# Row maxima of every attention step from row-tiled pairs over three banks, and one exponential per head

### Which function is being tuned?

```python
# part 1: group norm, a small convolution gate, 8-head attention and two 64-wide attentions
scores = einsum('bhqd,bhkd->bhqk', qh, kh) / sqrt(16)      # 8 heads, 1024 x 1024 each
standard_out = einsum('bhqk,bhkd->bhqd', softmax(scores), vh)
for wqm, wkm, wvm in ((wq0, wk0, wv0), (wq1, wk1, wv1)):   # the "multi" attention
    sc = einsum('bqd,bkd->bqk', msh @ wqm.T, enc @ wkm.T) / sqrt(64)
    parts.append(einsum('bqk,bkd->bqd', softmax(sc), enc @ wvm.T))
# ... feed-forward, group norm, residual
# part 2: t = t + attention(layernorm(t))                  # 8 heads of 16 again
# part 3: t = t + mixture of 8 experts, two for each token
```

### Which lines change?

All 160 blocks of an image's first attention and all 128 of its second are made as pairs of matmuls in different row tiles: 32 rows of the high parts of q and of k, with the other head of each tile masked to zero (`k_even`, and a new `k_odd` = k - `k_even`, which GpSimd makes); the multi attention's pairs go over 64 rows as before. The maxima's banks are three instead of two, and the reduction is one of 512 columns for each block, also where one of 1024 columns took a pair. The scores have three banks instead of four, one exponential of 512 columns per head, and head 3 of a step is computed at the start of the next step. The waits of the blocks on the spreading DMA are dropped, and for family a they wait for `k_even` and `q1_a` instead. The high part of q of family b goes to a buffer of its own (`mrow`).

```diff
-OB = 4
-SM = 5
-MX = 6
+SC_BANKS = 3
+MX = 3
+MX_BANKS = 3
+OB = 6
+SM = 7
...
+            def odd_keys(n):
+                pool.wait_ge(done["k_even"], n)
+                pool.tensor_tensor(k_odd[:, :], parts[:, 0, 0, :], k_even[:, :], ALU.subtract
+                                   ).then_inc(done["k_odd"], 1)
...
-            def max_block(f, j):
+            def max_pair(f, j):
...
-                    pe.wait_ge(spread[0][0], 16 * 2 * PIECES)
+                    pe.wait_ge(done["k_even"], 1 + token)
+                    pe.wait_ge(done["q1_a"], 2)
...
-                if n >= 2:
-                    pe.wait_ge(blocks_used[f], n - 1)
-                slot, tile = slot_of(a, u // 2), u % 2 * NT // 2 + t
-                pe.matmul(ps[:, MX + n % 2, :], qs[0:ROWS, slot, h, tile * P:(tile + 1) * P],
-                          ks[0:ROWS, slot, h, cols(k)], start=True, stop=True).then_inc(blocks_ready[f], 1)
...
+                if n >= 2:
+                    pe.wait_ge(blocks_used[f], n + 2 - MX_BANKS)
+                for i in range(2):
+                    out = ps[:, MX + (n + i) % MX_BANKS, :]
+                    if u == 4:
+                        rows, tile, keys, queries = slice(MD * i, MD * (i + 1)), t, kmh, qmh
+                    else:
+                        rows, tile = slice(32 * (h + i), 32 * (h + i + 1)), u % 2 * NT // 2 + t
+                        keys, queries = (k_even, k_odd)[u // 2], high_part(a, 1)
+                    pe.matmul(out, queries[rows, tile * P:(tile + 1) * P], keys[rows, cols(k)],
+                              start=True, stop=True).then_inc(blocks_ready[f], 1)
...
-            def scores(a, n, pr):
+            def head_scores(a, n, h):
...
+                m = GH * n + h
...
-                if n >= 1:
-                    pe.wait_ge(exp_done[a], 2 * (n - 1) + pr + 1)
+                if m >= SC_BANKS:
+                    pe.wait_ge(exp_done[a], m - SC_BANKS + 1)
...
             def attention_step(a, n, blocks, run):
-                for f, j in blocks[0:1]:
-                    max_block(f, j)
+                if run and n:
+                    head_scores(a, n - 1, 3)
+                for f, j in blocks[0:2:2]:
+                    max_pair(f, j)
                 if run:
-                    scores(a, n, 0)
-                for f, j in blocks[1:2]:
-                    max_block(f, j)
+                    head_scores(a, n, 0)
+                    head_scores(a, n, 1)
+                for f, j in blocks[2:4:2]:
+                    max_pair(f, j)
                 if run:
-                    scores(a, n, 1)
-                for f, j in blocks[2:3]:
-                    max_block(f, j)
-                if run and n:
-                    weigh_values(a, n - 1)
-                for f, j in blocks[3:]:
-                    max_block(f, j)
+                    head_scores(a, n, 2)
+                    if n:
+                        weigh_values(a, n - 1)
+                for f, j in blocks[4::2]:
+                    max_pair(f, j)
...
+            def head_exp(a, n, h):
+                m = GH * n + h
+                act.wait_ge(scores_ready[a], m + 1)
+                act.activation(prob[:, n % 3, h, :], ps[:, SC + m % SC_BANKS, :], ACT.Exp, scale=HD ** -0.5
+                               ).then_inc(exp_done[a], 1)
+
             def exps(a, n):
+                if n:
+                    head_exp(a, n - 1, 3)
                 if n >= 3:
                     act.wait_ge(pv_done[a], n - 2)
-                for pr in range(2):
-                    act.wait_ge(scores_ready[a], 2 * n + pr + 1)
-                    act.activation(prob[:, n % 3, 2 * pr:2 * pr + 2, :], ps[:, SC + 2 * pr:SC + 2 * pr + 2, :], ACT.Exp,
-                                   scale=HD ** -0.5).then_inc(exp_done[a], 1)
+                for h in range(3):
+                    head_exp(a, n, h)
...
             def reduce_block(f, j):
...
-                        dve.wait_ge(blocks_ready[f], n + 2)
-                        dve.tensor_reduce(cells[:, :, t], ps[:, MX:MX + 2, :], AX.X, ALU.max).then_inc(blocks_used[f], 2)
...
+                dve.tensor_reduce(blockmax[:, unit_of(j), cell_of(j), k:k + 1], ps[:, MX + n % MX_BANKS, :], AX.X, ALU.max
+                                  ).then_inc(blocks_used[f], 1)
```

More of the change, by code:

```diff
@@ L111, in blocks_at @@
         return range(0)
-    return range(first + (end - first) * (n - at) // steps, first + (end - first) * (n - at + 1) // steps)
+    pairs = (end - first) // 2
+    return range(first + 2 * (pairs * (n - at) // steps), first + 2 * (pairs * (n - at + 1) // steps))
 def conv_blocks(n):
@@ L236, in build @@
         mrow = sb("mrow", [P, S], BF16)
+        q_high = mrow
         one_b = sb("one_b", [P, P], BF16)
@@ L249, in build @@
         k_even = sb("k_even", [P, S], BF16)
+        k_odd = sb("k_odd", [P, S], BF16)
         rows_x = [prob[:, 0, 2 + k, :] for k in range(2)]
@@ L339, in build @@
             "ln_var_e", "ln_rstd_e", "ln_e", "xe", "gate_diff", "gate_exp", "routes", "tile_e",
-            "b1t", "k_even", "slots", "gates", "gate_t", "gate_k", "weighted", "combined")}
+            "b1t", "k_even", "k_odd", "slots", "gates", "gate_t", "gate_k", "weighted", "combined")}
         warmed = sem("warmed")
@@ L356, in pair_bank, with high_part @@
             return (OB, SM)[h]
+        def high_part(a, i):
+            return q_high[:, :] if (a, i) == (1, 1) else parts[:, i, 0, :]
         def early_banks(d):
             if d < UNDER_EXPERTS:
-                return pair() if d % 2 else ps[:, MX:MX + 2, :]
-            at = (MX, SC, SC + 2)[(d - UNDER_EXPERTS) % 3]
+                return pair() if d % 2 else ps[:, MX + 1:MX + 3, :]
+            at = (MX + 1, SC, SC + 2)[(d - UNDER_EXPERTS) % 3]
             return ps[:, at:at + 2, :]
@@ L438, in spread_parts @@
                 sp.wait_ge(done[f"{'kq'[i]}3_{'ab'[a]}"], 2 if a == 0 else 1)
-                sp.dma_start(parts_dram[a, i], parts[:, i, :, :]).then_inc(parts_out[a][i], 16)
+                if (a, i) == (1, 1):
+                    sp.dma_start(parts_dram[a, i, :, 0, :], high_part(a, i)).then_inc(parts_out[a][i], 16)
+                    sp.dma_start(parts_dram[a, i, :, 1:3, :], parts[:, i, 1:3, :]).then_inc(parts_out[a][i], 16)
+                else:
+                    sp.dma_start(parts_dram[a, i], parts[:, i, :, :]).then_inc(parts_out[a][i], 16)
             def spread_group(a, i, g):
-                sp.wait_ge(parts_out[a][i], 16)
+                sp.wait_ge(parts_out[a][i], 32 if (a, i) == (1, 1) else 16)
                 for run, count in enumerate(RUNS):
@@ L614, in pool_program @@
                 gather_rows()
+            def odd_keys(n):
+                pool.wait_ge(done["k_even"], n)
+                pool.tensor_tensor(k_odd[:, :], parts[:, 0, 0, :], k_even[:, :], ALU.subtract
+                                   ).then_inc(done["k_odd"], 1)
+                pool.wait_ge(done["k_odd"], n)
             if token:
@@ L617, in pool_program @@
                 rstd("ln_rstd_b", NT)
+                odd_keys(1)
                 gather_rows()
@@ L627, in pool_program @@
                                            ALU.subtract).then_inc(done[f"{x}3_a"], 1)
+                if token:
+                    pool.wait_ge(blocks_used["b"], 2 * UNIT)
+                pool.wait_ge(done["k1_a"], 2)
+                pool.tensor_tensor(k_even[:, :], parts[:, 0, 0, :], even[:, :].to_broadcast([P, S]), ALU.mult
+                                   ).then_inc(done["k_even"], 1)
+                pool.wait_ge(done["k_even"], 1 + token)
                 for h in range(2):
@@ L642, in pool_program @@
                         pool.tensor_tensor(dst, dst, shifted(tb), ALU.add).then_inc(done["conv_in"], 1)
+                if token:
+                    pool.wait_ge(blocks_used["b"], HEAD_BLOCKS)
+                pool.wait_ge(done["conv_in"], 6)
+                odd_keys(1 + token)
                 for h in range(2):
@@ L674, in max_block @@
                 if f == "b" and j == B_EARLY:
-                    pe.wait_ge(spread[1][0], 16 * 2 * PIECES)
+                    pe.wait_ge(blocks_used["b"], B_EARLY)
                 if f == "b" and j == 2 * UNIT:
[L677 to L681, removed]
-                if n >= 2:
-                    pe.wait_ge(blocks_used[f], n - 1)
-                slot, tile = slot_of(a, u // 2), u % 2 * NT // 2 + t
-                pe.matmul(ps[:, MX + n % 2, :], qs[0:ROWS, slot, h, tile * P:(tile + 1) * P],
-                          ks[0:ROWS, slot, h, cols(k)], start=True, stop=True).then_inc(blocks_ready[f], 1)
-            def multi_pair(j):
-                _, t, k = block_of(j)
+                    pe.wait_ge(done["k_odd"], 1)
                 if j == HEAD_BLOCKS:
@@ L720, in early_pair @@
                     rows = slice(32 * (h + i), 32 * (h + i + 1))
-                    pe.matmul(early_banks(d)[:, i, :], parts[rows, 1, 0, tile * P:(tile + 1) * P],
```

(38 more changed lines are left out.)

### What did one profiled run look like?

One profiled execution on the slowest core, in us unless ns is written; L12 is line 12 of the kernel. 1 busy time (PEld: TensorE's weight loads), 2 busy tenths in 40 slices (PEclk: granted clock), 3 DMA queues, 4 the chain that ended last, 5 costly groups with the idle time before them and its releaser, 6 DMA issues. The chain is left out here.

```text
span 3518.6 us, 43672 instructions
## 1 busy us (share of the span) xinstructions
PE 2887.2 (82%) x15502; PEld 1193.5 (34%) x15502; DVE 2252.6 (64%) x4177; ACT 1704.1 (48%) x2519; POOL 634.5 (18%) x558
## 2 busy tenths in 40 slices
PE   3789788988889797997889788897979878897955
PEld 1225222262225332262223522253322622234325
DVE  4765867467674777557674766648775676847750
ACT  1355354545455364554555455553645445553523
POOL 3010322013010220103220220102210041202222
PEclk9899799988999799997999899997989989998967
DMA  4015320072103530163101620134300631026314
GB/s 99 1 49 158 64 49 31 26 194 45 26 31 108 120 61 8 44 176 67 29 32 60 167 50 14 38 124 97 61 26 25 179 66 26 32 71 156 61 49 154
DMA packets 171619, 252.93 MB, mean 72 GB/s; under 512 B 26324, under 2 KB 80288, under 8 KB 171216
## 3 DMA queue, kind: packets, MB, share of 16 engines
q1 hardware_dynamic: 162127, 230.65, 26.1%
q0 software_dynamic: 9216, 18.89, 2.1%
HBM read 192.59 MB, written 56.86 MB: 71 GB/s over the span
## 5 line engine op out<-in xcount | busy, mean ns | idle before, releaser
L1278 DVE TENSOR_REDUCE blockmax<-ps 128x1 f32<-128x512 f32 x1656 | 1087.8, 685 | 464.5 <-PE ps L685 454.7
L1105 ACT ACTIVATE prob<-ps 128x1024 f32<-128x1024 f32 x1024 | 997.7, 1021 | 684.5 <-PE ps L861 675.1
L685 PE MATMUL ps<-ks,qs 96*128 96x512 bf16 x1656 | 665.5, 415 | 289.5 <-DVE blockmax L1278 186.7
L861 PE MATMUL ps<-qs,ks 99*128 99x512 bf16 x2048 | 638.1, 401 | 13.3 <-DMA qs<-maxrow_dram 10.3
L685 PEld LDWEIGHTS ps<-ks,qs 96*128 96x128 bf16 x1656 | 161.4, 102 | 978.4 <-DVE blockmax L1278 749.9
L1149 ACT ACTIVATE prob<-ps,b1t 128x128 f32<-128x128 f32 x828 | 235.7, 368 | 183.2 <-PE ps L960 183.2
L578 POOL TENSOR_TENSOR rs<-vn,vec 128x1 f32<-128x1 f32 (+1 forms) x43 | 42.8, 996 | 1519.0 <-DVE vn L1227 1020.4
L861 PEld LDWEIGHTS ps<-qs,ks 99*128 99x128 bf16 x2048 | 199.2, 103 | 280.6 <-issue 88.0
L875 PE MATMUL ps<-prob,va_b 128*32 128x512 f32 x2048 | 287.8, 635 | 0.0
L875 PE MATMUL ps<-prob,va_a 128*32 128x512 f32 x2048 | 285.1, 630 | 0.0
L1289 DVE TENSOR_REDUCE blockmax<-ps 128x2 f32<-128x1024 f32 x224 | 260.6, 1217 | 9.6 <-PE ps L721 6.5
(11 more groups left out here) (225 smaller groups left out, 3345.1 us busy)
## 6 DMA issues: line engine op xcount, KB each, us to landing
shared<-in_w SPq DMA_DIRECT2D x108, 256.0 KB, 3.1
prob<-in_w SPq DMA_DIRECT2D x108, 256.0 KB, 3.6
parts_dram<-parts SPq DMA_DIRECT2D x34, 768.0 KB, 5.5
ks<-parts_dram SPq DMA_DIRECT2D x204, 128.0 KB, 4.6
qs<-parts_dram SPq DMA_DIRECT2D x204, 128.0 KB, 7.2
routed<-in_w SPq DMA_DIRECT2D x90, 256.0 KB, 3.8
xe<-in_w SPq DMA_DIRECT2D x54, 256.0 KB, 3.2
oatt<-in_w SPq DMA_DIRECT2D x54, 256.0 KB, 3.6
```

The source lines that it names most:

```text
L685: pe.matmul(ps[:, MX + n % 2, :], qs[0:ROWS, slot, h, tile * P:(tile + 1) * P], ks[0:ROWS, slot, h, cols(k)], start=True, stop=True).then_ ...
L861: mm = pe.matmul(ps[:, SC + h, :], ks[:, slot_of(a, g), h, t * P:(t + 1) * P], qs[:, slot_of(a, g), h, cols(q)], start=True, stop=True)
L1105: act.activation(prob[:, n % 3, 2 * pr:2 * pr + 2, :], ps[:, SC + 2 * pr:SC + 2 * pr + 2, :], ACT.Exp, scale=HD ** -0.5).then_inc(exp_done ...
L1278: dve.tensor_reduce(blockmax[:, unit_of(j), cell_of(j), k:k + 1], ps[:, MX + n % 2, :], AX.X, ALU.max).then_inc(blocks_used[f], 1)
```

### How long did it take before?

| | before |
|---|---|
| median of 3 runs | 3523.8 us |
| the profiled execution's own time | 3520.42 us |
| span of its trace | 3518.6 us |
| TensorE matmul, busy | 2887.2 us (82%), 15502 matmuls |
| VectorE, busy | 2252.6 us (64%) |
| ScalarE, busy | 1704.1 us (48%) |
| GpSimd, busy | 634.5 us (18%) |
| granted TensorE clock, mean | 0.916 |

### What was predicted before the run?

The prediction took no engine as full and the fixed order of hand-overs between engines as the bound. It summed 70 + 45 + 25 - 10 = 130, rounded down to 125 us, giving 3400 us, range 3300 to 3500.

### Did it help?

New time over old: 1.0282, so slower.

The changed kernel takes 3621.8 us (median) where the kernel before takes 3522.3 us: a ratio of 1.0282, 95% interval 1.0262 to 1.0303. It is slower by 99 us, outside the range of 3300 to 3500 us. Executions that take over 1.5% longer than the fastest of the same kernel count as slow, and medians and ratios leave them out except where all runs are given.

A forecast was written before the change was run, and what follows sets the result against it.

The forecast's parts named there:

- 70 us from plain steps: Steps without small products: fall from 3.26 to about 2.85 us, 0.4 us for some 22 steps per image, 8 images.
- No engine is full in these steps; they hand work to each other in a fixed order: In the steps touched, TensorE, VectorE and ScalarE wait on each other; VectorE stood idle for 455 us, TensorE for 187.
- A block of a pair costs TensorE 0.21 us instead of 0.40: Maxima blocks on TensorE: busy for 0.40 us as a block alone, 0.21 us as a block of a row-tiled pair.
- 25 us from steps with small products: Some 30 steps per image with small products: 0.1 us gained in each, 25 us in all.
- 45 us from the multi attention's pairs: The 128 pairs lose most of their 0.5 us of idle time, less a little for two short reductions: 45 us.
- 10 us lost in the steps without maxima: ScalarE's exponentials grow from 2 x 0.97 to about 4 x 0.57 us per step, not hidden here: some 10 us lost.
- The strongest way to the other side: Value matmuls wait for head 3's late exponential, 0.6 us in 30 steps per image, 145 us; plain steps gain half: about 3590 us.

The follow-up runs named there:

- the score side alone: The changed kernel with its blocks as single 96-row matmuls at the four old places, without k_even and k_odd for them; banks and scores stay changed: 3514.8 us, ratio 0.9967.

### Why was the prediction wrong?

The forecast was 3400 us, a gain of about 125 us from plain steps (those without small products), multi-attention pairs and steps with small products; the kernel became 99 us slower, 3621.8 us.

**The main cause is time that TensorE spends at 1.2 GHz with the 32-row matmuls: 49 us.** The kernel spends 862 us at 1.2 GHz where the kernel before spends 591. With the pairs' matmuls over 96 rows of the spread parts instead (the same two places, and no `k_odd`) it took 3549.9 us with 579 us at 1.2 GHz; the changed kernel with `k_odd` out of the way took 3598.6 us with 795 us. The second, 32-row kernel is longer in the stretches where its time at 1.2 GHz is longer, and TensorE's idle time there is the same, 221 and 228 us. At the start of the second attention (third image) the clock rises 8.4 us after the first score with 96 rows and over 40 us after it with 32. A kernel that issued 32-row blocks singly at the old four places took 4030.7 to 4130.4 us: five steps of the first attention ran at 0.50 with TensorE busy for 32.70 of 32.70 us, and with 96-row blocks at the same places at 1.00.

How the shape does this is not shown. The 32-row blocks also run at 1.00: in that same kernel, through 99.5 us of the second attention. And one stream of 120 matmuls, with 64-row blocks in it, ran in one kernel at 1.00 in six images and at about 0.50 in two (23.10 and 40.50 us). So the shape does not fix the level; with these blocks more of the time is spent at the low one. The 32-row kernels also differ from the 96-row ones in the values (the other head's rows are zero), in GpSimd's work and in the waits on DMA, which were not tried one by one.

The Trainium skill (TensorE: Matmul & The Clock Gate, What's actually happening) says that the gate follows how busy TensorE has been recently. By the busy time of the rows this case does not agree: the same 120 matmuls had TensorE busy for 40.50 of 40.50 us at 0.51 and for 23.10 of 23.10 us at 1.00. The measurement decides; what sets the level stays open.

**The second cause is the order, 35 us, give or take 12.** With 96-row matmuls, two blocks at once at two places of the step took 3549.9 us, one at a time at four places 3514.8 us. The second pair needs a bank that VectorE must empty first, and then a score, the values, a score and any small product stand in front of the next first pair, while VectorE is idle (0.65 us in a plain step). In the second attention's steps 7 to 30, at full clock in all these traces but for 4 us, the kernel before takes 742 us, the one with the score side alone 749, with the two places 766, and the changed kernel 763. So 16 of the 35 us are seen there without the clock; the rest lies where the clock differs as well.

Order and shape act together. With the values moved between the pairs, and the blocks still 32-row pairs, the kernel went from 3621.8 to 3561.9 us and from 862 to 711 us at 1.2 GHz. So the split into 49 and 35 us holds for the way in which the kernels were changed one into the other; another way would divide the loss otherwise.

**The third cause is GpSimd's new `k_odd` under the experts, 23 us.** It ran beside VectorE's subtraction for the third part of k, which took 2.74 us instead of 1.23; the matmuls behind it came later, and the clock fell for 6.8 us (third image). With `k_odd` made later the kernel took 3598.6 us. The Trainium skill (SBUF — State Buffer, SBUF: two separate sides) says that a VectorE operation with two SBUF inputs and a GpSimd operation that reads SBUF lock each other out of a shared port pair for the whole instruction. The trace agrees: the subtraction started at 1175.35, `k_odd` ended at 1174.88 + 2.13 = 1177.01, and 1177.01 + 1.23 = 1178.24 is near the subtraction's end at 1178.09 us.

These three and the score side (three banks and one exponential per head, alone 3514.8 us against 3525.2, so -10 us) add up to 97 of the 99 us, each as the difference of two runs.

The prediction, step by step:

- *What was left out: the clock.* This is the step that failed by the most. The page before showed the clock at 0.916, and the sum was made as if it stayed there; a cost in clock was not among the ways to the other side. It fell to 0.881, 271 us more at 1.2 GHz.
- *70 us from plain steps.* None of it came, and the start of the sum was misread. The 3.26 us taken for a plain step hold a small product (TensorE runs it at 912.33); the step in front of it took 3.15 us. The eight steps of the second attention that have no small product of their own took 201.6 us over the eight images before and 206.2 us after, at full clock: 3.14 us became 3.13, and the 2.84 us of those right behind a small product, already the value forecast, became 3.13 too (two longer ones, 3.39 and 4.17, fell to 3.21 and 3.78). I set the plain step near its four reductions because there were three banks; a pair needs two of them, so the second pair waits for the first.
- *No engine is full in these steps; they hand work to each other in a fixed order.* Right, and it should have led me to walk through the new order.
- *A block of a pair costs TensorE 0.21 us instead of 0.40.* Busy time over count fell as I read it, but busy time is not what the order pays. At full clock two 96-row blocks add up to 0.67 us from the score in front to the score behind, a row-tiled pair to 0.64 us: the change between row tiles and full height costs about 0.1 us each way, and the next weights are then not loaded ahead. TensorE got back 0.03 us per pair.
- *25 us from steps with small products.* None of it came. In the second attention's steps 7 to 19 many went from 3.70 to 4.08 us; with the score side alone they took 3.96.
- *45 us from the multi attention's pairs.* About 20 us came: the first attention's steps 18 to 25, which hold them, took 251 us before and 232 after, at full clock. The stretch around them, steps 7 to 25, is only 7 us shorter, with 56 us more at 1.2 GHz in it.
- *10 us lost in the steps without maxima.* Right: 13 us, 2.40 us per step where four exponentials were hidden less well.
- *The strongest way to the other side: head 3's exponential behind small reads, 3590 us.* The side was right, and that the measured time lies near 3590 us is luck. The wait exists: with the score side alone a step with a small product took 3.96 us instead of 3.70, because a score waits for that exponential. But that is 0.26 us and not 0.6, other steps gain, and in sum that kernel took 3514.8 us, 0.9967 (0.9940 to 0.9994) of the kernel before.

My first theory after the result fell as well. I thought the clock fell because the pairs took matmul time away; with two score matmuls of each early step issued twice, the time at 1.2 GHz went only from 862 to 814 us and the kernel to 3641.9 us. That the single 32-row blocks, with as many matmuls per step as before, did far worse speaks against it too.

### What carries over to other kernels?

Before trading full-height matmuls for row tiles inside a stream of full-height ones, read the start-to-start times in place and not the busy time per matmul, and look at the granted clock of each stretch: a change of the matmuls' shape can cost more in clock than it saves in matmul time. Read the time of a step from several steps, and see what else runs in them. Give two blocks that are issued together banks for both while the next engine still works on the ones before. A new GpSimd operation goes where VectorE is not working on two SBUF inputs.

### What did the runs show of the hardware that was not expected?

- One stream of 120 matmuls, TensorE busy throughout, ran in one kernel in 23.10 us at a granted clock of 1.00 and in another image in 40.50 us at 0.51.
- With single 32-row matmuls of 512 columns between 99-row ones and fp32 value matmuls, five steps stayed at 0.50 with TensorE busy for 32.70 of 32.70 us; with 96 rows at the same places they ran at 1.00. Later in the same kernel the 32-row matmuls ran at 1.00 for 99.5 us.
- Behind a 32-row matmul a 99-row matmul started 0.32 us later, behind a 96-row one 0.22 us; the next weight load began with the matmul in the first case, 0.01 us after the start of the matmul ahead in the second.
- Beside a GpSimd subtraction of 2.13 us, VectorE's subtraction of two SBUF tensors took 2.74 us instead of 1.23.
